# LayerNorm rows of the last FFN chunk split to 16 bits in SBUF and turned by transposing DMAs

**Profiler page.** How to read it: one execution, slowest core, us unless ns; L and a number is a source line. 1 busy time by engine, 2 the same in 40 slices (tenths; PEclk the granted TensorE clock), 3 DMA queues, 4 the chain that set the end, 5 groups by cost and what they waited for, 6 DMA issues and landing times.

```text
span 874.0 us, 11724 instructions
## 1 busy us (share of the span) xinstructions
PE 795.0 (91%) x4033; PEld 327.6 (37%) x4033; DVE 701.0 (80%) x1212; ACT 425.0 (49%) x580; POOL 431.3 (49%) x640
## 2 busy tenths in 40 slices
PE   3999999988989969989998988888899799999997
PEld 1555454533334524434433211111123344334443
DVE  5887746769998668798846799999997888977886
ACT  4796556465333234433302477777763444333442
POOL 0488868986661008746674947943912022111121
PEclk9999999999999989999999999999999999999999
DMA  9745553342210050000170103213522000000001
GB/s 365 239 126 160 161 144 101 108 119 64 62 25 1 1 216 1 1 0 1 37 109 2 36 14 59 62 30 43 56 26 25 1 1 0 1 25 25 0 1 49
DMA packets 49337, 54.54 MB, mean 62 GB/s; under 512 B 11660, under 2 KB 40316, under 8 KB 49276
## 3 DMA queue, kind: packets, MB, share of 16 engines
q1 hardware_dynamic: 41980, 47.86, 20.1%
q0 software_dynamic: 7296, 5.91, 4.2%
HBM read 41.02 MB, written 2.10 MB: 49 GB/s over the span
## 4 chain that ended last, share of the span: by engine, by line
PE 53%; DVE 28%; issue 8%; ACT 6%; POOL 3%; DMA 0%; DVEq 0%; ACTq 0%
PE ps L1509 14%; PE ps L1373 11%; DVE work L1275 10%; PE ps L1374 10%; PE ps L1375 10%; PE ps L1662 3%; ACT work L649 3%; DVE wa L1120 2%; DVE wa L1131 2%; PE ps L1635 2%; DVE wa L874 1%; PE ps L1382 1%; POOL wa L551 1%; PE ps L1456 1%; POOL work L530 1%
## 5 line engine op out<-in xcount | busy, mean ns | idle before, releaser
L1509 PE MATMUL ps<-work,wf 128*128 128x512 f16 x896 | 237.7, 387 | 16.6 <-DVE wa L1131 6.6
L530 POOL TENSOR_TENSOR work<-work 128x512 f16<-128x512 f32 x56 | 64.8, 1157 | 267.1 <-ACT work L739 267.1
L1275 DVE TENSOR_REDUCE work<-ps 128x1 f16<-128x512 f32 x256 | 159.8, 683 | 7.1 <-PE ps L1635 7.0
L781 ACT ACTIVATE wa<-ps 128x1024 f32<-128x1024 f32 x128 | 126.0, 1023 | 57.3 <-PE ps L1648 57.3
L1120 DVE SCALAR_TENSOR_TENSOR wa<-ps,work,wa 128x512 f32<-128x512 f32 x168 | 125.2, 745 | 23.8 <-PE ps L1509 19.5
L1131 DVE SCALAR_TENSOR_TENSOR wa<-ps,work,wa 128x512 f32<-128x512 f32 x168 | 125.4, 746 | 22.6 <-PE ps L1509 17.3
L1509 PEld LDWEIGHTS ps<-work,wf 128*128 128x128 f16 x896 | 85.6, 99 | 136.1 <-DVE wa L1131 16.1
L730 ACT ACTIVATE wa<-ps,work 128x512 f32<-128x512 f32 x112 | 76.1, 679 | 105.5 <-PE ps L1509 105.5
L1373 PE MATMUL ps<-wa,work 128*128 128x512 f16 (+1 forms) x328 | 121.5, 370 | 4.8 <-DVE wa L874 3.6
L1374 PE MATMUL ps<-wa,work 128*128 128x512 f16 (+1 forms) x328 | 121.5, 370 | 0.0
L1375 PE MATMUL ps<-wa,work 128*128 128x512 f16 (+1 forms) x328 | 121.3, 370 | 0.0
(11 more groups left out here) (146 smaller groups left out, 1175.1 us busy)
## 6 DMA issues: line engine op xcount, KB each, us to landing
work<-in_gate_z SPq DMA_DIRECT2D x28, 128.0 KB, 2.9
work<-in_gate_w SPq DMA_DIRECT2D x28, 128.0 KB, 3.0
work<-in_up_z SPq DMA_DIRECT2D x28, 128.0 KB, 2.8
work<-in_up_w SPq DMA_DIRECT2D x28, 128.0 KB, 2.9
work<-in_down_z SPq DMA_DIRECT2D x28, 128.0 KB, 3.0
work<-in_down_w SPq DMA_DIRECT2D x28, 128.0 KB, 2.2
work<-in_down_s SPq DMA_DIRECT2D x28, 128.0 KB, 2.9
work<-in_qkvw SPq DMA_DIRECT2D x1, 3072.0 KB, 10.5
```

The costliest lines, as they stand in the source:

```text
L530: pool.tensor_tensor(h_t[b][1], h_f[b], h_t[b][0], ALU.subtract).then_inc(hf_lo, 1)
L781: act.activation(probs[kb % PB][:, t % 2, :, :], ps[:, 3 + t % 2 * 2:5 + t % 2 * 2, :], ACT.Exp, scale=HD ** -0.5).then_inc(exp_done, 1)
L1275: dve.tensor_reduce(maxima[:, p % 2, at:at + 1], ps[:, r % 3, :], AX, ALU.max).then_inc(max_done, 1)
L1509: mm = pe.matmul(ps[:, bank, :], w[:, g, ib * P:(ib + 1) * P], x_in[part][:, g, :], start=part == 0, stop=part == 1)
```

**Old kernel.**

| | before |
|---|---|
| time, median of 3 runs | 877.84 us (876.42 to 879.66) |
| the profiled execution, its own time | 875.93 us |
| its span in the trace | 874.0 us |
| TensorE matmul busy | 795.0 us, 91% |
| VectorE busy | 701.0 us, 80% |
| ScalarE busy | 425.0 us, 49% |
| GpSimd busy | 431.3 us, 49% |
| chain that ended last | PE 53%, DVE 28%, issue 8%, ACT 6%, POOL 3%, DMA 0% |

**Reference program.**

```python
x = x + attn_a(layernorm(x))          # gated MLP that prunes half of its values
x = x + ffn(layernorm(x), ...)
x = x + attn_b(layernorm(x), ...)     # 32 heads
x = x + ffn(layernorm(x), ...)        # the change acts in here

def ffn(x, ...):
    gate_proj = dequantize(gate_w, gate_s, gate_z, 128)
    up_proj   = dequantize(up_w, up_s, up_z, 128)
    down_proj = dequantize(down_w, down_s, down_z, 128)
    return jnp.dot(silu(jnp.dot(x, gate_proj)) * jnp.dot(x, up_proj), down_proj)
```

**Change tried.** For the rows of chunk (1, 1) alone, TensorE, PSUM and the two evictions are left out of the turn. ScalarE rounds `xn[j]` from SBUF to the fp16 high half `row_half[j][0]` in block 12 of chunk (1, 0), once the row tile is normalized. VectorE subtracts it for the low half, row tiles 0 and 1 at the end of block 13, row tiles 2 and 3 after the last product. The sync engine then issues 32 transposing DMAs from SBUF to SBUF (4 row tiles, 2 halves, 4 blocks of 128 x 128 fp16, 32 KB each), in the order row tile 0 high, row tile 0 low, row tile 1 high, and so on. The first matmul of chunk (1, 1) waits for all 32. The stores of the result stand behind them in the same queue.

```diff
+        at = FREE + HB * CT
+        row_half = [[f16(work16, 2 * at + (2 * j + k) * H, H) for k in range(2)] for j in range(CH)]
@@ sync
+            for j in range(CH):
+                for k, ready in enumerate((half_hi, half_lo)):
+                    sp.wait_ge(ready, j + 1)
+                    for hb in range(HB):
+                        sp.dma_start(x_t[k][:, hb, j * P:(j + 1) * P], row_half[j][k][:, hb * P:(hb + 1) * P],
+                                     transpose=True).then_inc(half_turned, 16)
@@ scalar
-            ffn_chunk(1, 0)
-            norm(2 * CHUNKS + 1, x_t[0])
+            def half_high(n):
+                if n == FB - 2:
+                    for j in range(CH):
+                        act.wait_ge(ln_norm, CH * (2 * CHUNKS + 1) + j + 1)
+                        act.activation(row_half[j][0], xn[j], ACT.Copy).then_inc(half_hi, 1)
+
+            ffn_chunk(1, 0, half_high)
             ffn_chunk(1, 1)
@@ vector
                         if n in (FB - 3, FB - 2):
                             ln_normed(following, range(2) if n == FB - 3 else range(2, CH))
+                        if f == 1 and n in (FB - 1, FB):
+                            for j in (0, 1) if n == FB - 1 else (2, 3):
+                                dve.wait_ge(half_hi, j + 1)
+                                dve.tensor_tensor(row_half[j][1], xn[j], row_half[j][0], ALU.subtract)\
+                                   .then_inc(half_lo, 1)
@@
             ffn_chunk(1, 0, lambda j: projected(1, j), 1)
-            ln_low(2 * CHUNKS + 1, x_t)
             ffn_chunk(1, 1, lambda j: ffn_added(1, 0, (j,)))
@@ tensor
-                pe.wait_ge(ln_lo, CH * (2 * CHUNKS * f + c + 1))
+                if (f, c) == (1, 1):
+                    pe.wait_ge(half_turned, 2 * CH * HB * 16)
+                else:
+                    pe.wait_ge(ln_lo, CH * (2 * CHUNKS * f + c + 1))
@@
-            ffn_chunk(1, 0, next_rows(2 * CHUNKS + 1))
+            ffn_chunk(1, 0)
             ffn_chunk(1, 1)
```

More of the change, by code:

```diff
@@ L305, in hybrid_layers @@
         end_inv, end_div, end_hi, end_lo = sem("end_inv"), sem("end_div"), sem("end_hi"), sem("end_lo")
+        half_hi, half_lo, half_turned = sem("half_hi"), sem("half_lo"), sem("half_turned")
         o_full, o_added, bias_added = sem("o_full"), sem("o_added"), sem("bias_added")
```

**Effect.** The edit cost 3.5% of the run time.

| | before | after |
|---|---|---|
| time, median | 877.13 us (876.07 to 879.66, 4 runs) | 908.47 us (4 runs) |
| ratio of times | 1 | 1.0348 (95% interval 1.0325 to 1.0372) |
| span of the profiled execution | 874.0 us | 905.5 us |
| TensorE matmul busy | 795.0 us | 793.8 us |
| VectorE busy | 701.0 us | 696.8 us |

One execution of the changed kernel took 1078.27 us at a mean granted clock of 0.744; it counts in the median of the four and is left out of the ratio; the other three took 907.38, 907.89 and 909.05 us.

What follows compares the result with a forecast made beforehand. TensorE was taken to bound the kernel up to the last chunk boundary, VectorE close behind. The DMAs would land at 770.0 + 23.8 + 2.1 = 795.9 against a 776.6 start, 19 us lost: 897 us, range 886 to 914.

Steps and rivals of the forecast that it cites:

- The wait was not given back: After the last chunk's late start: nothing regains the 19 us lost, since TensorE is the bound of that chunk too.
- the issue price of one transposing DMA: Sync queue before the last chunk: about 0.85 us each as an estimate, 23.8 us for the 28 left, 19 us lost.
- The plain price: Sync queue: 0.555 us per plain 32 KB DMA; at that price the last would land at 787.6, 11 us lost.
- The estimate worked out from it: Transposing DMAs before the last chunk: at the skill's 1309 ns each, one after another, about 32 us.
- The expected microsecond from TensorE: Up to the last chunk boundary: 16 transposes removed, 2.07 us of TensorE, most of the gain capped, 1 us at best.
- late evictions: End of the old chunk: an eviction late behind the halves made by VectorE and ScalarE can eat the 1 us gain.
- The strongest way not to be slower: Transposing DMAs issue far below plain price, halves run ahead, all landed by 776: about 877 us; within half a per cent 0.06.

**Why the prediction was right, and where it was too low.**

**Main cause.** The changed kernel is 3.5% slower because the last chunk waits for 32 transposing DMAs that one queue issues one after another, about 1.275 us apart (1.27 at 16 KB each, 1.31 at 128 KB). Without the DMAs, and with everything else of the change in place (the last chunk then computes on zeros), the kernel took 878.64 us, ratio 1.0011 (0.9986 to 1.0035) to the kernel before; with them it took 908.47 us and TensorE stood idle for 31.18 us in a row. With the same data turned by 8 DMAs of 128 KB in place of 32 of 32 KB it took 886.10 us.

**Direction and mechanism: right.** The forecast was 897 us (886 to 914), slower, because 28 of the 32 DMAs can only be issued once the first low half is there, in strict order, on a path that nothing overlaps. The measured 908.47 us is in the range. The first low half was expected at 770.0, and its first DMA begins at 770.81: the VectorE sum ahead of it began at 769.44, where the kernel before had it at 768.62. The wait was not given back: from the start of the last chunk's first matmul to the end, the span has 97.4 us before and 97.1 after.

**The term that was mis-sized: the issue price of one transposing DMA.** It was put at 0.85 us, one and a half times that of a plain one, with no row that showed a transposing DMA. It is about 1.275 us. From the first of the 28 issues to the last the queue took 806.00 - 770.81 = 35.2 us, where the forecast had 28 x 0.85 = 23.8, so 11.4 us were missing (one slow issue of 2.1 us is in the 35.2). With the first issue 0.8 us later and a landing of 2.4 us where 2.1 was put in, the last chunk starts at 808.45 and not at the 795.9 of the forecast. The plain price was itself read too low: 0.555 us each in bursts of four, 0.65 when 28 plain copies of the same blocks ran in a row.

**The Trainium skill.** The page "VectorE: DVE Perf Modes", section "The three transpose paths", has 1309 ns for a 128x128 bf16 tile by DMA. The estimate worked out from it, with 28 such DMAs one after another, is about 32 us and comes close to the 31.5 us by which the span grew. What that figure agrees with in these traces, for fp16, is the time from one issue to the next in the queue, 1.275 us. A DMA of four such blocks held the queue for 1.27 us too, and one of half a block for 1.23, so here it isn't to be multiplied by the blocks of a larger DMA. The page "DMA: Bandwidth & Descriptors", section "Rules for kernel authors", says to coalesce many small transfers into one large one; the step from 32 DMAs to 8, 22 us less, agrees.

**The expected microsecond from TensorE: it didn't come.** The forecast gave 1 us at best for the 16 transposes left out (2.07 us of TensorE), kept it out of its sum, and said that late evictions could eat it. A late eviction did come. ScalarE now waits in block 12 for VectorE to normalize the last two row tiles (L1035) before it rounds them (L822), and its next eviction (L741) comes late. The waits of the changed kernel around there (us in total, times, longest):

```profile
DVE wa L1136 <- ACT wa L741: 1.3, 1, 1.3
...
ACT work L822 <- DVE work L1035: 0.8, 1, 0.8
...
PE ps L1529 <- ACT wa L741: 0.6, 1, 0.6
```

VectorE waited 1.3 us once for ScalarE's eviction and TensorE 0.6 us. With two subtractions ahead of it as well, VectorE came to the last product (L1137 before, L1153 after) at 773.01, not 771.40, and TensorE then waited 1.16 us for the product's high part. Before:

```profile
771.40 0.69 DVE L1137 SCALAR_TENSOR_TENSOR work<-wa,work 128x512 f32<-128x512 f32 x1
...
775.76 1.03 PE L1551 MATMUL ps<-wf,work 128*128 128x512 f16 x4
```

After:

```profile
773.01 0.69 DVE L1153 SCALAR_TENSOR_TENSOR work<-wa,work 128x512 f32<-128x512 f32 x1
```

The old chunk's last matmul ends 0.5 us later than before (777.27 and 776.79), although 2.07 us of transposes are gone. With the DMAs left out the ratio to the kernel before was 1.0011, so the sum of these effects can't be told from zero; how much of it each of them makes is not shown.

**The strongest way not to be slower** was that transposing DMAs issue at a small part of the plain price. Each took 1.275 us of the queue, about twice the 0.65 of a plain one when 28 of either ran in a row.

**What to carry to other kernels.**

A turn of a 128x512 row tile that TensorE does in 0.6 us isn't free to give to the DMA queue: count the DMAs left after the last input is ready, times the queue's price of one, plus a landing, and compare it with the gap that is really open. Where transposing DMAs are wanted, issue few and large ones, since the queue's price goes by their number, and issue them well ahead of the need: 32 of them are 41 us of the queue. Taking work from the busiest engine just ahead of a handover gave nothing here, where the same edit delayed the small operation on another engine that the handover waits for.

**What the runs showed of the hardware.**

The issue price of a transposing DMA hardly changed from 16 KB to 128 KB (1.23 to 1.27 us held). One issue in each of the four traces with transposing DMAs took 1.8 to 2.1 us, the one that began between 775.8 and 777.6, and among the plain copies one at 777.95 took 0.85 where the others took 0.60; what makes it is open.

TensorE's clock fell to its lower level (0.50, which is 1.2 GHz) in the long wait, in which TensorE did nothing, and by the account of the spans that cost nothing beyond the wait itself. The windows of the changed kernel from the first matmul of the last chunk on (stretch, length, busy time of TensorE, its weight loads, VectorE, ScalarE and GpSimd with the number of instructions, granted clock, DMA share, GB/s):

```profile
808.00:812.00 4.00, 3.55 (x9) 1.07 (x10) 0.75 (x1) 1.35 (x2) 0.00 (x0) 0.50 0.00 0
812.00:816.00 4.00, 3.37 (x15) 1.11 (x13) 3.81 (x6) 1.23 (x3) 0.00 (x0) 0.96 0.07 27
816.00:820.00 4.00, 3.01 (x11) 0.65 (x10) 3.89 (x7) 1.32 (x2) 1.02 (x1) 1.00 0.29 109
820.00:824.00 4.00, 2.54 (x12) 1.19 (x13) 3.31 (x6) 1.21 (x2) 0.13 (x1) 1.00 0.35 131
```

The same windows of the kernel before, whose chunk starts at 776.62:

```profile
777.00:781.00 4.00, 3.65 (x17) 1.28 (x15) 2.68 (x4) 1.37 (x2) 0.00 (x0) 1.00 0.01 2
...
785.00:789.00 4.00, 1.67 (x6) 0.40 (x5) 3.94 (x7) 1.83 (x3) 1.16 (x1) 0.92 0.11 42
789.00:793.00 4.00, 4.00 (x13) 1.51 (x12) 2.09 (x3) 0.19 (x1) 0.00 (x0) 0.66 0.24 89
```

Before, the clock fell 8 to 16 us into the chunk, after a thin stretch of TensorE (1.67 us busy in four); after, it was low for the first 4 us and full where the other had its dip. Each loses its clock once, and the rest of the span is 97.4 and 97.1 us. That is no rule. With the same 32 DMAs as plain copies TensorE waited 12.96 us, began the chunk at the lower level and fell again 12 us later, and its rest was 98.3 us:

```profile
789.00:793.00 4.00, 1.29 (x4) 0.43 (x4) 0.00 (x0) 0.22 (x1) 0.00 (x0) 0.50 0.15 33
...
805.00:809.00 4.00, 4.00 (x13) 1.42 (x11) 2.20 (x3) 0.17 (x1) 0.00 (x0) 0.61 0.23 88
```
